# No unread products, held loads on another semaphore, retention values ahead of a gate product, last softmax inverse on ScalarE

## The edit

- TensorE no longer does nine products that nobody reads, which stood ahead of its first query.
- The last six loads wait for the first tile of the retention output (`o1`) and no longer for the second block's retention scores (`r`).
- TensorE does the retention values of block 0 ahead of the gate product of block 1; ScalarE and VectorE follow with the squares, the tanh and the gate product.
- In the softmax, two groups of transposes of tile (0, 1) and their exponentials go ahead of block 1's cross queries.
- The last softmax inverse moves from a VectorE reciprocal to logarithm and exponential on ScalarE, ahead of the load of the GELU table; block 1's cross output goes one feed-forward part earlier, and a bias sum on GpSimd goes ahead of two GELU subtractions.

```diff
@@ sync
-            eng.wait_ge(S["r"], 2)
+            eng.wait_ge(S["o1"], 1)
             load(w2_raw...), load(ones...), load(wfc_sb...), load(b1_sb...), load(bfc_sb...), load(b2_sb...)
@@ tensor
-            def unread_products():
-                eng.wait_ge(S["w_zero"], 1)
-                for _ in range(9):
-                    eng.matmul(big[:, 3, 0, 0:P], all_mean[:, :], all_mean[:, :], start=True, stop=True)
...
-            unread_products()
             first_query()
...
             values(1)
-            gate_inputs(1)
             ret_values(0, 0)
             ret_values(0, 1)
+            gate_inputs(1)
             ret_scores(1)
...
             prob_values(0, 0, 0)
+            shift_transposes(0, 1, 0)
+            shift_transposes(0, 1, 1)
             cross_queries(1)
             prob_values(0, 0, 1)
             cross_scores(1, 0)
-            shift_transposes(0, 1, 0)
-            shift_transposes(0, 1, 1)
             shift_transposes(0, 1, 2)
...
             feed_forward(0, 1)
+            cross_out(1)
             feed_forward(0, 2)
-            cross_out(1)
             feed_forward(0, 3)
@@ scalar
+            input_high("cT", 0)
+            squares(0)
             gate_tanh(1)
-            input_high("cT", 0)
             eng.preload_act_table_set("natural_log_exp_and_others")
-            squares(0)
             input_high("cT", 1)
...
             weight_signs(1)
+            exponent(0, 1, 0)
+            exponent(0, 1, 1)
             cross_queries(1)
             weight_logs(0, 0)
             weight_inverses(0, 0)
-            exponent(0, 1, 0)
-            exponent(0, 1, 1)
             exponent(0, 1, 2)
...
             exponent(1, 1, 3)
+            weight_logs(1, 1)
+            weight_inverses(1, 1)
             eng.preload_act_table_set("gelu_and_others")
             gelu(0, 0)
@@ vector
-            def last_inverse():
-                tile_done(eng, "pv", 1, 1)
-                eng.reciprocal(oT[1][:, 1, :, :], mix_bank[:, 1, :].rearrange("p (c s) -> p c s", c=KC))\
-                   .then_inc(S["rd"], 1)
...
-            gate_product(1)
             input_low("cT", 0)
             gated(0)
+            gate_product(1)
             decayed(1, 0)
...
             ternary(1, 0)
-            last_inverse()
             normalize(1, 1)
@@ gpsimd
             plus_bias(1, 1)
+            plus_bias(0, 2)
             gelu_low(0)
             gelu_low(1)
             norm_rstd(1, 2)
-            plus_bias(0, 2)
             plus_bias(1, 2)
```

## The program it belongs to

```python
# 1 retention, 16 heads of 16, rotary (xpos) on Q and K, D a decay table, causal
ret = einsum('bnsd,bntd->bnst', Q, K) * D
Y   = einsum('bnst,bntv->bnsv', ret, V)
Yn  = group_norm_per_head(Y) * gn_weight + gn_bias
G   = X @ W_G
x   = layernorm(x + (G * sigmoid(G) * Yn) @ W_O)
# 2 cross attention, 32 query heads of 8 on 8 key/value groups
x   = layernorm(x + softmax(q k^T / sqrt(8)) v @ Wfc.T + bfc)
# 3 feed forward, both weights quantised to -1, 0, 1 by their mean size
x   = layernorm(x + gelu(x @ w1_q.T + b1) @ w2_q.T + b2)
```

## Baseline

| | us |
|---|---|
| runs of the kernel before | 103.97 and 109.8 |
| time of the profiled execution | 103.67 |
| its span on the slowest core | 101.6 |
| TensorE matmuls busy | 84.0 (83%) |
| VectorE busy | 78.0 (77%) |
| ScalarE busy | 59.2 (58%) |
| GpSimd busy | 31.2 (31%) |

### Profiler output for the unedited kernel

One profiled execution on the slowest core, in us unless ns is written; L12 is line 12 of the kernel. 1 busy time (PEld: TensorE's weight loads), 2 busy tenths in 40 slices (PEclk: granted clock), 3 DMA queues, 4 the chain that ended last, 5 costly groups with the idle time before them and its releaser, 6 DMA issues.

```text
span 101.6 us, 3129 instructions; the slowest of 8 cores (98.0 to 101.6 us)
## 1 busy us (share of the span) xinstructions
PE 84.0 (83%) x1330; PEld 72.5 (71%) x1330; DVE 78.0 (77%) x131; ACT 59.2 (58%) x106; POOL 31.2 (31%) x38
## 2 busy tenths in 40 slices
PE   6969299989879977999768969999499894999900
PEld 6957299979749874878556748787399792999900
DVE  3922995997669593569999999699965787689871
ACT  5045107498929975599977588545687941267000
POOL 7700086039999105000031000000003639620040
PEclk9999859999999999999999999999999999999998
DMA  0978999950008900000000000000000000000113
GB/s 20 279 194 239 271 320 295 286 190 4 6 13 290 325 22 0 0 10 0 0 0 6 0 0 6 0 0 6 0 0 6 6 0 0 0 0 0 45 58 103
DMA packets 4764, 7.63 MB, mean 75 GB/s; under 512 B 1168, under 2 KB 2704, under 8 KB 4496
## 3 DMA queue, kind: packets, MB, share of 16 engines
q1 hardware_dynamic: 4608, 7.19, 23.5%
q10 hardware_dynamic: 144, 0.26, 0.9%
HBM read 6.92 MB, written 0.52 MB: 73 GB/s over the span
## 4 chain that ended last, share of the span: by engine, by line
PE 58%; DVE 17%; DMA 8%; issue 7%; ACT 4%; POOL 2%; SPq 1%; POOLq 1%; DVEq 0%
PE pair L289 11%; DMA xpos<-in_c_xpos 8%; PE big L276 7%; PE pair L564 5%; PE pair L488 5%; PE pair L438 5%; PE pair L373 4%; PE pair L276 3%; DVE e_max L1007 3%; PE pair L506 3%; PE big L470 3%; ACT heads_b L769 3%; PE pair L512 3%; PE pair L271 3%; DVE bn L979 3%
## 5 line engine op out<-in xcount | busy, mean ns | idle before, releaser
L769 ACT ACTIVATE heads_b<-pair 128x512 f32<-128x512 f32 x16 | 8.7, 595 | 5.5 <-PE pair L488 5.5
L1007 DVE TENSOR_REDUCE e_max<-big 128x16 f32<-128x1024 f32 x8 | 9.7, 1211 | 2.4 <-PE big L470 2.4
L1204 POOL TENSOR_TENSOR w_lo<-q_par,w_hi 128x512 fp32r<-128x512 f32 x2 | 3.1, 1546 | 25.1 <-ACT w_hi L647 25.1
L1018 DVE TENSOR_TENSOR heads_a<-big,e_max 128x1024 f32<-128x1024 f32 x8 | 9.8, 1222 | 0.2
L488 PE MATMUL pair<-ident,heads_a 128*128 128x128 f32 x64 | 8.7, 278 | 1.1 <-issue 0.7
L488 PEld LDWEIGHTS pair<-ident,heads_a 128*128 128x128 f32 x64 | 7.0, 142 | 2.9 <-issue 2.9
L1218 POOL TENSOR_TENSOR x_b<-x,bfc_sb 128x256 f32<-128x256 f32 x4 | 2.8, 729 | 17.6 <-DVE x L998 17.6
L564 PE MATMUL pair<-w2q,w_lo 128*128 128x256 f32 x32 | 8.2, 292 | 0.0
L564 PE MATMUL pair<-w2q,w_hi 128*128 128x256 f32 x32 | 7.9, 282 | 0.0
L289 PE MATMUL pair<-T_lo,w_hi 128*128 128x256 f32 x24 | 5.3, 307 | 2.1 <-DVE T_lo L895 2.1
L276 PE MATMUL big<-T_lo,w1q 128*128 128x256 f32 x32 | 6.8, 295 | 0.0
(11 more groups left out here) (146 smaller groups left out, 239.1 us busy)
## 6 DMA issues: line engine op xcount, KB each, us to landing
w_raw<-in_w SPq DMA_DIRECT2D x2, 1024.0 KB, 7.7
xT_in<-in_xt SPq DMA_DIRECT2D x2, 256.0 KB, 5.3
decay<-in_c_decay SPq DMA_DIRECT2D x1, 512.0 KB, 9.5
cT_in<-in_ct SPq DMA_DIRECT2D x2, 256.0 KB, 7.3
x_in<-in_x SPq DMA_DIRECT2D x2, 256.0 KB, 10.1
out<-x_b SPq DMA_DIRECT2D x4, 128.0 KB, 1.7
heads_a<-in_wqk ACTq DMA_DIRECT2D x1, 256.0 KB, 5.3
heads_a<-in_wqk SPq DMA_DIRECT2D x1, 256.0 KB, 5.9
```

The source lines that it names most:

```text
L769: eng.activation(pT[i % 2][:, r, :, :, :].rearrange("p a b c -> p (a b c)"), turn_bank[r % 2].rearrange("p a b -> p (a b)"), ACT.Exp, scal ...
L1007: eng.tensor_reduce(e_max[n][:, heads], score_rows(half), AX.X, ALU.max).then_inc(S["xm"], 1)
L1018: eng.tensor_tensor(e_sb[i % 2][:, heads, :], score_rows(half), bcast(e_max[n][:, heads], 2, SEQ), ALU.subtract).then_inc(S["xd"], 1)
L1204: eng.tensor_tensor(h_lo[:, part, :], h_sb[0][u], h_hi[:, part, :], ALU.subtract)\
```

## A guess before measuring

Bounds: early TensorE's clock and VectorE's rotary work, then the softmax round TensorE-ScalarE-VectorE, then block 1's cross output and normalisation. 1.1 + 0.5 - 0.2 = 1.4 us off about 103.8 gives 102.4 us, range 100.9 to 104.4.

## On the chip

Faster: a run takes 0.71% less time than it did.

The kernel after the change takes 103.13 us (median of 39 executions, 102.0 to 108.9); the kernel before, run beside it, takes 104.06 us (38 executions). The ratio is 0.9929, with a 95% interval of 0.9907 to 0.995: 0.7% faster, about 0.7 us. Executions in which one half of the chip was disturbed are left out of every ratio, and not of the medians. The execution profiled took 102.96 us, its slowest core 100.9 us.

A forecast was written before the change was run, and what follows sets the result against it.

The forecast's parts named there:

- Their 4.2 us cost nothing: Start: the unread products lie ahead of the first loads and cost nothing; without them about 1.1 us reaches the rest.
- The slow query: Start, without the products: first query 3.4 us in place of 1.8, ending near 9.6 us, before the rotary table at 10.09.
- The drop to half clock at 12 us: Start: without the products TensorE's idle stretch shrinks to about 0.7 us, no drop to 0.50, following 22 products gain 1.8 us.
- The later loads change nothing on the path: Held loads, issued later: no effect on the path, 0 us in the sum.
- The softmax: Two transposes moved forward start the exponentials earlier; that path gains about 1.1 us, VectorE's idle 0.96 us passes 0.5.
- The end: No 1.76 us reciprocal gains about 1 us; GELUs 3.1 us later, inverse root 83.7 to 84.2; 0.2 us charged.
- The earlier retention values change nothing: Retention: doing these values earlier changes nothing on the path, 0 us in the sum.
- The strongest way to the other side: Start, end: query and keys 1 us late, first hidden products starved 1.5 us, 106.3 us; over 2% slower: chance 0.07.

## Looking back

### Why the prediction was wrong, though its total came near

The forecast was 102.4 us, 1.4 us under 103.8, by 1.1 us at the start, 0.5 in the softmax, a loss of 0.2 at the end, and nothing from the held loads and the retention order. The kernel went from 104.06 to 103.13 us, and by the ratio it gained 0.7 us, half of the forecast. What decides the outcome: the softmax and the end gain 0.8 us each, and leaving out the nine products, which the forecast counted as a gain, costs about 2 us. The kernel after with the nine products put back takes 100.82 us, 2.3% under before; without them it is 0.7% under before.

- **"Their 4.2 us cost nothing", and leaving them out gains 1.1 us: this step failed.** That the products stand ahead of the first loads is right, and so is the first query at half pace without them: 3.75 us in place of 1.8 to 2.0. Two things were wrong.
  - The slow query was to end while VectorE still waited for the rotary table. That was read on core 4, whose table landed at 10.06 us, the latest of the eight (7.71 to 10.06). In the kernel after the tables landed at 7.90 to 9.16 us, and on all eight cores VectorE began right behind the query instead, 0.3 to 1.8 us after the table was there. In the kernel before that is so on two cores.
  - The drop to half clock at 12 us that was to be avoided stood on two of the eight cores of the kernel before, the profiled one being one of them. In the ten traces it stands on 5 of the 32 cores that run the nine large products and on none of the 48 that don't. So it does stay away without them, as forecast, but seldom was there. (It covers 18 product instructions on core 4, not 22 products.)

  Nine small products in place of the large ones, which make the start cold at the same count of instructions, made the kernel before 0.9% slower.
- **What the forecast didn't have: the products are also 36 instructions.** TensorE gets its instructions in blocks of 256, and in the retention it uses 128 instructions in about a microsecond (64 of the records in the trace are products, 64 weight loads). Where the next block comes late, TensorE stands idle at a block's end. In the kernel after it does so for 0.65 to 1.21 us in block 1's retention values, on six of eight cores. With small products put in, which restore the count and not the warm start, that idle time is gone on all eight, and the kernel went from 103.13 to 101.51 us. A block ends in these values in both kernels, after 98 of the 128 products and after 80. What differs is how soon the packet with the next block begins after the end before it: 2.0 to 3.5 us in the kernel after, 0.5 to 1.9 us in the kernel after with nine products put in, small or large.
- **"The later loads change nothing on the path": this failed too, and by the most.** With the products alone left out and the loads at their old place the kernel took 110.39 us. The block that TensorE needed came behind the held loads, and it stood still for up to 5.58 us, after which the granted clock was 0.50 from 38.9 to 42.6 us. In the kernel after with only the loads put back: 108.48 us. The new wait of the loads holds them until block 1's retention values are done, and so keeps 5 us away that leaving out the products would bring (103.13 us in place of 108.48). The two edits can't be judged one by one. In the kernel before, the packet of the block began 0.1 to 0.9 us ahead of the first packet of the held loads on all eight cores (at 30.04 us on core 4), and the block was there in time; with the products left out it began 3.7 to 4.9 us behind that packet. At their old place the loads follow the end of the second retention scores. They were issued 0.79 us after the block's end in the kernel before and 0.56 us after it without the products, as 18 fewer product instructions lie between. That this is what turns the order round is not shown. The later loads alone, in the kernel before, were not run.
- **The softmax: the mechanism was right, the size was off.** Forecast 0.5 us, measured 0.8: VectorE's idle 0.96 us ahead of the next maximum went to nothing.
- **The end: forecast a loss of 0.2 us, measured a gain of 0.8.** Two parts of the chain were told rightly: block 1's residual sum behind its cross output came 0.9 us earlier, and the GELU table load went from 75.06 to 78.32 us on the profiled core, with the two subtractions on GpSimd 3.3 us later. But the inverse root behind them came only 0.05 us later, counted from the last softmax sums (6.42 us for 6.37), where the forecast had 0.5. And what follows it was missed. In the kernel before, a bias sum on GpSimd ran at the same time as VectorE's normalisation of block 1, and the normalisation took 1.54 us:

```profile
83.66 1.03 POOL L1199 TENSOR_TENSOR rstd<-rstd,minus_half 128x2 f32<-128x2 f32 x1 [1.75 <-DVE rstd L987]
84.66 1.45 POOL L1218 TENSOR_TENSOR x<-x_in,b_sb 128x256 f32<-128x256 f32 x2
84.72 1.54 DVE L998 TENSOR_SCALAR x_in<-x_in,bn,rstd 128x256 f32<-128x256 f32 x2 [0.62 <-POOL rstd L1199]
```

  In the kernel after that bias sum is done 12 us earlier, in idle time, and the same two instructions take 0.74 us; the inverse root takes 0.72 us instead of 1.03. That is 1.1 us less behind the start of the root.

```profile
83.82 0.72 POOL L1188 TENSOR_TENSOR rstd<-rstd,minus_half 128x2 f32<-128x2 f32 x1
84.58 0.74 DVE L993 TENSOR_SCALAR x_in<-x_in,bn,rstd 128x256 f32<-128x256 f32 x2
...
85.46 1.84 POOL L1207 TENSOR_TENSOR x<-x_in,b_sb 128x256 f32<-128x256 f32 x2 [0.92 <-DVE x_in L993]
```

  The bias sum's place was not changed by itself, but the traces separate it well. In the four kernels with the old end the two normalisation instructions take 0.80 to 0.82 us each beside the bias sum, on all 32 cores; in the six with the new end they take 0.40 to 0.42 us, as every other normalisation of that size does. The Trainium skill, "SBUF — State Buffer", section "SBUF: two separate sides", describes a pair of ports that VectorE and GpSimd share as an exclusive lock. The rows agree in direction; each instruction took 0.4 us longer, which is less than one whole GpSimd sum of 0.7 us. The edits near the end alone, with no other part of the change, gave the same 0.8 us. The late GELUs are not free either: the first hidden products now wait 0.57 us for GpSimd's second subtraction, and the chain that ends last runs through them.
- **"The earlier retention values change nothing": right.** Alone in the kernel before they gave 103.17 us, a ratio of 0.9969 whose interval (0.9911 to 1.0026) holds 1, and undone in the kernel after 102.99 us beside 103.13.
- **The strongest way to the other side**, a cold start and starved hidden products, 106.3 us, named two effects that are there and sized them too large: the first hidden products waited 0.57 us in place of 1.5, and the cold start cost 0.2 to 0.9% where 1 us was put.

That the total came near is luck: 1.1 us of gain at the start were a loss of about 2, against 1.3 us more in the softmax and the end than forecast. The rest, about a microsecond, is not assigned to an edit. With the products put back, the first stretch takes 27.27 us where the kernel before has 27.92, by the later loads, the retention order or the spread of the cores.

What stays open: when TensorE's sequencer, which hands it its instructions, asks for a block. In TensorE's list of instructions, blocks end at records 700 and 956 of the trace, and the one at 956 lies in block 1's retention values. The packet for what follows it begins 2 to 3.5 us after TensorE crosses record 700 in the kernel after and 1.2 to 1.7 us after it in the kernel before, and no run tells why.

### What to carry to other kernels

An instruction that does nothing isn't free to add or to remove: it shifts where in the program every later end of TensorE's instruction blocks falls. Where TensorE shows idle time with no wait in the middle of a series of small products, count its instructions between such places; if they are 256 apart, look at what the DMA queues move when the next block is due, and keep large loads from starting before that block's packet has. And before a clock drop or a wait is charged to a kernel, look at all eight cores; a profile of the slowest one shows its own bad luck.

### What the runs showed of the hardware that was not expected

- A block of 16 KB of instructions, fetched behind large loads, left TensorE idle for 3.12 to 5.58 us on the eight cores of the kernel before with the nine products alone left out. Over the 80 cores of the ten traces, TensorE had idle time of over 0.4 us at the block's end in block 1's retention values wherever that block's packet began 2.6 us or more after the end before it, and nowhere where it began within 2.4 us.
- Nine products of 32 rows by 64 columns of weights took 4.10 us, those of 128 by 128 took 4.21 us. After the large ones the first query took 1.9 to 2.0 us on six of the eight cores of the kernel before (2.80 and 3.75 us on the other two), after the small ones 3.4 to 3.8 us on all eight. The granted clock reads 1.00 in both, so the cold start shows only in the durations.
- A normalisation of two instructions on VectorE took 1.54 us beside a GpSimd sum and 0.74 us without it. In the ten traces, 64 such instructions ran beside a GpSimd sum of 128x256 and took 0.80 to 0.82 us each; all the others took 0.40 to 0.42.
